# Two additions over [128, 1024] moved from GpSimd to VectorE in a fused AdaLN, HGRN mixer and MoE layer

**Trace summary.** The page is one execution under the profiler, slowest core; times in us unless marked ns, Lnnn a source line. Parts: engine busy times, 40 slices in busy tenths (PEclk is TensorE's granted clock), DMA queues, the critical chain, the costliest instruction groups (busy, mean ns, idle before and its releaser), DMA issues. The chain is left out here.

```text
span 1079.8 us, 23632 instructions
## 1 busy us (share of the span) xinstructions
PE 856.6 (79%) x6272; PEld 646.6 (60%) x6273; DVE 754.9 (70%) x2039; ACT 465.9 (43%) x826; POOL 491.1 (45%) x460
## 2 busy tenths in 40 slices
PE   4799898888898998888207999999999999993000
PEld 3356465555555555555206889889889888882000
DVE  4578988888888988887634555555555555552997
ACT  3366555556565455454103344434433443341331
POOL 1024766666666766666640333333333333332444
PEclk9799988889899988888557999999999999997555
DMA  4211122222222122122172333332333333324996
GB/s 137 86 51 57 44 81 89 83 88 88 88 93 67 65 83 88 58 73 83 45 210 70 99 84 92 98 98 84 93 96 98 86 93 94 98 78 128 350 344 218
DMA packets 82349, 112.18 MB, mean 104 GB/s; under 512 B 9280, under 2 KB 69184, under 8 KB 82320
## 3 DMA queue, kind: packets, MB, share of 16 engines
q1 hardware_dynamic: 69360, 76.31, 24.6%
q0 software_dynamic: 12960, 35.54, 9.0%
HBM read 63.88 MB, written 47.94 MB: 104 GB/s over the span
## 5 line engine op out<-in xcount | busy, mean ns | idle before, releaser
L1053 POOL DMA_INDIRECT expert_y<-arena x142 | 139.9, 985 | 281.5 <-ACT arena L1098 241.1
L553 POOL DMA_INDIRECT sorted_x<-arena x128 | 128.1, 1001 | 64.3 <-issue 35.6
L1179 PE MATMUL bank<-arena,WEH 128*128 128x256 f16 x568 | 156.0, 275 | 0.0
L1180 PE MATMUL bank<-arena,WEH 128*128 128x256 f16 x568 | 155.9, 275 | 0.0
L1181 PE MATMUL bank<-arena,WEL 128*128 128x256 f16 x568 | 155.9, 274 | 0.0
L1195 PE MATMUL bank<-WEH,arena 128*128 x568 | 154.9, 273 | 0.0
L1197 PE MATMUL bank<-WEH,arena 128*128 x568 | 154.8, 273 | 0.0
L1196 PE MATMUL bank<-WEL,arena 128*128 x568 | 154.8, 273 | 0.0
L1092 ACT ACTIVATE arena<-bank 128x512 f32<-128x512 f32 x142 | 84.8, 597 | 93.5 <-PE bank L1181 93.5
L1135 DVE TENSOR_SCALAR arena<-arena 128x512 f16<-128x512 f32 x142 | 60.6, 427 | 74.6 <-ACT arena L1092 70.5
L1098 ACT ACTIVATE arena<-bank 128x512 f32<-128x512 f32 x71 | 42.4, 597 | 149.8 <-PE bank L1197 149.8
(11 more groups left out here) (181 smaller groups left out, 2047.7 us busy)
## 6 DMA issues: line engine op xcount, KB each, us to landing
arena<-sorted_x SPq DMA_DIRECT2D x71, 258.0 KB, 3.0
arena<-expert_y SPq DMA_DIRECT2D x32, 512.0 KB, 5.7
X<-in_x SPq DMA_DIRECT2D x16, 512.0 KB, 5.0
arena<-in_w SPq DMA_DIRECT2D x16, 512.0 KB, 3.3
out_x<-X SPq DMA_DIRECT2D x16, 512.0 KB, 4.4
arena<-mod_rows SPq DMA_DIRECT2D x32, 128.0 KB, 5.3
arena<-mod_rows SPq DMA_DIRECT2D x16, 256.0 KB, 4.6
expert_y<-arena POOLq DMA_INDIRECT x142, 2.6
```

Of the source, the lines that this page charges most:

```text
L553: pool.indirect_dma_start(sorted_x, bass.IndirectOffsetOnAxis(ap=slots_b[:, i:i + 1], axis=0), buffer[:, i % J], None).then_inc(scattered. ...
L1053: pool.indirect_dma_start(expert_y, bass.IndirectOffsetOnAxis(ap=index[s][:, t:t + 1], axis=0), yo[s][:, t], None).then_inc(y_out[s].sem, 16)
L1179: nc.tensor.matmul(dst, WEH[:, cols], xh[s][:, m], start=m == 0, stop=False)
L1180: nc.tensor.matmul(dst, WEH[:, cols], xl[s][:, m], start=False, stop=False)
```

**Old kernel.**

- median of 3 runs: 1079.49 us (1079.05 to 1080.38)
- profiled execution: 1081.75 us, span 1079.8 us
- TensorE busy: 856.6 us (79%)
- VectorE busy: 754.9 us (70%)
- ScalarE busy: 465.9 us (43%)
- GpSimd busy: 491.1 us (45%)

**Task.**

```python
mod = (_silu(L0_c) @ L0_wmod).reshape(L0_c.shape[0], 6, 1, -1)
sa, ca, ga, sb, cb, gb = (mod[:, i] for i in range(6))
ga = (2 * (ga >= 0) - 1) * jnp.maximum(jnp.abs(ga), 0.25)      # gb likewise
h = _layernorm(x) * (1 + ca) + sa
# mixer: i, f, g = h @ Wi, h @ Wf, h @ Wg; causal convolution of 4 taps on i and f
# f = sigmoid(f); i = silu(i) * (1 - f); state = f * state + i   (scan over time)
# o = (state * rsqrt(mean(state^2) + eps) * g_norm * silu(g)) @ Wo
x = x + ga * o                                  # the residual that moves
h = _layernorm(x) * (1 + cb) + sb               # "+ sb" is the shift of h2 that moves
# ffn: rn = layernorm(h) * gamma + beta; probs = softmax(rn @ gate_w.T); top 2 of 8 experts
# y = sum over the 2 of prob * gelu(h @ w1[e].T) @ w2[e].T
x = x + gb * y
```

**Change tried.** Both additions leave GpSimd's program and stand in VectorE's. The shift follows the multiplication of the same rows, the residual follows the four products that write `attn`. Each waits on the semaphore of what VectorE itself wrote before. Formula, buffers and semaphores that others wait for stay as they were.

```diff
@@ GpSimd
-                    if has(c):
-                        scaled2.wait(pool, c)
-                        cs_in.wait(pool, c)
-                        rows = h2[1 - s][:, :, 0:C]
-                        nc.gpsimd.tensor_tensor(rows, rows, mod_cs[:, 0:1].to_broadcast([P, J, C]),
-                                                ALU.add).then_inc(h2_ok.sem, 1)
                     if has(d):
                         slot_ok.wait(pool, d)
                         tagged.wait(pool, d)
                         settle()
                         scatter(h2[s], range(SOON))
-                    if has(b):
-
-                        attn_ok.wait(pool, b)
-                        settle()
-                        xb = X[:, bass.ds(b * J, J), :]
-                        nc.gpsimd.tensor_tensor(xb, xb, attn, ALU.add).then_inc(x1_ok.sem, 1)
                     if has(n):
                         rstd(n, moments1, mv1, v1, var1, r1, rstd1)
@@ VectorE
                         rows = h2[1 - s][:, :, 0:C]
                         nc.vector.tensor_tensor(rows, rows, mod_cs[:, 1:2].to_broadcast([P, J, C]),
                                                 ALU.mult).then_inc(scaled2.sem, 1)
+                        scaled2.wait(dve, c)
+                        nc.vector.tensor_tensor(rows, rows, mod_cs[:, 0:1].to_broadcast([P, J, C]),
+                                                ALU.add).then_inc(h2_ok.sem, 1)
@@
                             nc.vector.scalar_tensor_tensor(attn[:, j], opj[j // 2][:, (j % 2) * C:(j % 2 + 1) * C],
                                                            rms[:, j:j + 1], mod_ga, ALU.mult,
                                                            ALU.mult).then_inc(attn_ok.sem, 1)
+                        attn_ok.wait(dve, b)
+                        xb = X[:, bass.ds(b * J, J), :]
+                        nc.vector.tensor_tensor(xb, xb, attn, ALU.add).then_inc(x1_ok.sem, 1)
```

**Estimate beforehand.** The prediction took a ring of waits through the scatters, about 30.7 us a sequence, to bound the kernel. Savings of 14 x 0.3 = 4 us and 2 to 3 us at the end led to 1074 us, range 1066 to 1083.

**After the run.** Run time went up by 0.75%.

The changed kernel takes 1088.34 us (1084.98 to 1089.88), the kernel before 1079.27 us (1077.5 to 1080.38) in the same series. The ratio is 1.0075 with an interval of 1.0053 to 1.0096: slower by 8 us by the ratio and by 9 us by the medians, where 1074 us were forecast. The profiled execution after is the fastest of its four: 1084.98 us, span 1083.2 us. The one before has a span of 1079.8 us. So the 3.4 us between the two profiles understate what the medians lose.

A forecast was written before the change was run, and what follows sets the result against it.

The forecast's parts named there:

- The price of the moved passes: On VectorE: shift and residual each cost 1.2 us plus 0.1 us of waiting for itself in a sequence.
- The gain at the rank products: VectorE's two small rank products take 2.29 us beside GpSimd's addition, about 0.3 us their own; 2.0 us come back.
- The slots: With the shift on VectorE, the places where the scatters write are ready 0.6 us earlier in a sequence.
- The moments of x1: With the residual on VectorE, these come a net 0.7 to 0.8 us later, and GpSimd now waits there.
- The last scatters: On GpSimd, after its power for x1: they come 0.3 us earlier in each sequence.
- The end of the stage: After the last sequence, a shorter residual step and two earlier shifts win together 2 to 3 us.
- The terms of the forecast: Over the stage, 14 x 0.3 = 4 us from the sequences, and 2 to 3 us after the last sequence.
- a ring of waits: Slots, scatters, landing, h2 normalise, second SiLU, square, sum of squares, VectorE again: about 30.7 us a sequence, 0.3 us earlier.
- The rival of the prediction: VectorE, not the wait for scatters, limits the ring; net 0.7 us goes through 14 times: 1087 us; slower 0.15.

**Why the prediction was wrong.**

**The main cause.** The changed kernel is slower (1088.3 against 1079.3 us) because GpSimd, relieved of its two additions, begins its subtraction for the expert weights over 128x1024 at a moment when VectorE is at the small operations of the routing (the choice of experts), and one of these then stands still until the subtraction has ended: 2.7 or 2.8 us in place of 0.2, in twelve of sixteen sequences. With nothing changed but one more wait, which holds that subtraction back until VectorE is through, the stall vanished and the kernel took 1071.5 us, below the kernel before. The same wait in the kernel before, where the subtraction began behind these operations anyway, changed nothing (1079.7 us).

**What was right.** The price of the moved passes: 1.22 to 1.23 us each on VectorE. The gain at the rank products: 2.29 us fell to 0.29, since no addition of GpSimd runs beside them. The following times are those of one sequence, counted from where VectorE takes up the sum of squares. The slots, which say where the scatters write, were said to come 0.6 us earlier, and came 0.74 earlier (5.79 us before, 5.05 after). The moments of x1, which the second norm needs, were said to come 0.7 to 0.8 us later, and came 0.5 later (16.89 and 17.41 us). The last scatters were said to be issued 0.3 us earlier, and ended on GpSimd 0.5 earlier (23.28 and 22.77 us). The end of the stage was to win 2 to 3 us, and won 1.9: from the last taking up of a sum of squares to the last small sum of the routing it took 41.9 us before (503.21 to 545.1) and 40.0 after (509.40 to 549.4). The terms of the forecast (4 us and 2 to 3 us off 1079.5) add up to about 1073 us, 1 us less than the 1074 us that it names.

**The step that failed.** The prediction took one sequence to be closed by a ring of waits: the scatters of the rows, their landing, ScalarE's normalise of h2 into the buffer that they read, the sum of squares, and VectorE again. It concluded that when the last scatters come 0.3 us earlier, the ring does too, and so 4 us would be won in fourteen sequences. It followed GpSimd only as far as the scatters, and left out what comes behind them in its program: the subtraction. And it left out what VectorE does between the moments and the offset (minus mean over deviation), which the normalise needs as well: the recurrence of the next sequence and the routing. In the kernel before the offset was ready 2.5 us ahead of the normalise (436.13, against a start at 438.66, when the scatter had landed). That slack covers VectorE's being 0.5 us later. It doesn't cover another 2.5 us of stall: the offset came 3.07 us later in a sequence (22.36 and 25.43 us after the sum of squares was taken up), and the normalise started 0.77 us later (24.89 and 25.66 us). The wait that ends last went over from the scatters to VectorE: over the stage ScalarE's normalise waited 34.9 us for the offset and 0.3 us for scatters, where before it had waited 35.7 us for scatters.

**The mechanism was known, but used for one place only.** The prediction saw that VectorE's rank products stand still under GpSimd's addition, and booked the 2 us as won. It did not ask where the remaining big GpSimd operation would land. That one had cost VectorE something before as well (a product of 0.69 us took 1.72), at another place, where VectorE had to wait for ScalarE anyway. The move took that collision away and made a dearer one.

**The rival of the prediction** was that VectorE's net 0.7 us would go through and give 1087 us. The number came out nearly right, and VectorE did become the limit, but through the stall and not through its added work: with both additions on VectorE and the subtraction held back the kernel took 1071.5 us, though VectorE did the same work. That is near the 1074 us of the forecast, which reckoned without the new collision, but not for its price alone: a sequence took 0.46 us less than in the kernel before (30.13 against 30.59), where 0.3 us were forecast, and part of that is a shorter wait for the sum of squares (14.9 us over the stage, against 17.4).

**The two halves.** The shift alone on VectorE took 1065.0 us, the residual alone 1099.5 us. Without the collision the residual costs 6.5 us on top of the shift (1071.5 less 1065.0), with it 23.4 us (1088.3 less 1065.0). So most of the residual's price is the collision. The 6.5 us are less certain, as the intervals of the two ratios to the kernel before overlap (0.992 to 0.9956, and 0.9846 to 0.9941 with the shift alone). Two things in the traces would fit them: the 1.23 us pass, which frees no stalled product in return, and longer waits of VectorE for the DMA that loads the shift and scale of h2 (9.2 us from 60 to 510 us, against 3.8 us with the shift alone moved). No run separates the two.

The Trainium skill, SBUF — State Buffer, section "Who interferes with whom", states that a VectorE instruction with two SBUF inputs contends with a GpSimd instruction that reads SBUF. It states too that a VectorE instruction in a 2-port mode, which a copy can enter, contends with GpSimd, and that whoever issues first then keeps the shared port pair for the whole instruction while the other fully blocks. The trace agrees on the contention: beside the subtraction the sum of two SBUF tiles took 2.71 us and the copy 2.79 us in place of 0.2, while products with one input from PSUM kept their 0.74 us beside GpSimd's residual. It doesn't show who issued first, as the sum is recorded as begun 0.5 us before the subtraction.

**What to carry to other kernels.**

Where two engines can shut each other out, a lighter program is also an earlier one: after a move, lay the remaining long operations of the relieved engine beside the other engine's program again, and look above all for short operations on the path to a wait. A small operation that takes ten times its own time in a trace points at such a collision. Here it was mended without moving work, by an order between the two: one wait, on an engine that in the changed kernel was busy for only 214 of 450 us. Split a change that moves two things before judging it: here one half wins 14 us, and the other loses 21 us.

**What the runs showed of the hardware.**

**The stall is recorded from before the subtraction.** In the changed kernel the small sum, 0.19 us by itself, is recorded as busy from 441.98 us, 0.5 us ahead of the recorded start of the subtraction at 442.51, beside the last scatter (441.52 to 442.48), and yet ends only with the subtraction; TensorE's products that wait for the sum start at 444.83 us. The scatter alone doesn't do this: with the subtraction held back, the sum began at the same distance from the scatter's end (433.71, 0.5 us before 434.21) and took 0.19 us. Where the sum began 0.7 us ahead of the subtraction (130.41 against 131.14), it took 0.19 us as well, and the copy behind it, begun at 130.52, took 2.79 us. The recorded times of GpSimd are rough, and how the subtraction holds up what is recorded as begun before it stays open. Beside a scatter alone, the copy of 128x4 took 0.36 us in place of 0.16 and ended as the scatter did.

**An addition on VectorE also holds up a scatter.** GpSimd's second indirect DMA of a sequence overlaps the residual where VectorE does it (426.81 to 428.04), and then takes 1.65 us:

```profile
427.23 1.65 POOL L553 DMA_INDIRECT sorted_x<-arena  x1 [0.30 <-issue]
```

In the kernel before and with the shift alone moved, the same scatter took 0.96 us; in the changed kernel it took 1.50 to 1.67 us in thirteen of the sixteen sequences. The Trainium skill, SBUF — State Buffer, section "Who interferes with whom", reports a probe in which a tensor_tensor of VectorE did not stall DMA, and infers as the reason that it takes only the read interface of the shared pair, while making descriptors needs the write interface. Here GpSimd's indirect DMA did stand still beside a tensor_tensor, for 0.7 us; which part of it stood still these rows don't show. It cost nothing in this sequence, as GpSimd waited 1.01 us for VectorE's moments next.

**A sequence also hangs on TensorE's clock.** In the run with the subtraction held back, the sixteen products of the sum of squares took 1.95 us in one sequence and 3.57 us in the next:

```profile
407.37 1.95 PE L927 MATMUL bank<-ones,arena 128*128 128x1 f32 x16 [1.88 <-ACT arena L592]
```

```profile
438.07 3.57 PE L927 MATMUL bank<-ones,arena 128*128 128x1 f32 x16 [2.60 <-ACT arena L592]
```

The granted clock was 1.00 from 404 to 410 us (2.4 GHz), and 0.61 on average from 436 to 442 us, part of it at 1.2 GHz. TensorE had stood idle for 1.88 us before the first and 2.60 us before the second. VectorE waited 0.19 us for the first and 1.82 us for the second. The sequence that ended at the first of these waits took 28.59 us and the one that ended at the second 32.33 us; the 1.6 us between the two rows are part of that, and more than the 0.6 us by which the whole change moved a sequence on average. With the shift alone moved, the same products took 1.95 us at 426.68 us, at a granted clock of 1.00 (424 to 429 us). In the kernel before they took 3.58 us at 410.16 us, at 0.66 on average (408 to 414 us). So a part of what the shift alone won goes with a higher clock (waits for the sum of squares of 9.1 us in place of 17.4). Why the clock was granted differently isn't shown.
